# A drain and an earlier index copy in the gather loop of a graph network's neighbour sums

**Profiler page.** The page is one execution under the profiler, slowest core; times in us unless marked ns, Lnnn a source line. Parts: engine busy times, 40 slices in busy tenths (PEclk is TensorE's granted clock), DMA queues, the critical chain, the costliest instruction groups (busy, mean ns, idle before and its releaser), DMA issues. The chain is left out here.

```text
span 9582.4 us, 123266 instructions
## 1 busy us (share of the span) xinstructions
PE 6229.2 (65%) x26564; PEld 4706.3 (49%) x26565; DVE 4703.1 (49%) x10894; ACT 2951.7 (31%) x6917; POOL 5754.6 (60%) x6146
## 2 busy tenths in 40 slices
PE   8767777777777787885888655554444464454521
PEld 4345555555566676663887344443333343332321
DVE  6667777777777756785666311111111132221216
ACT  4344444444444411121222133333333211110100
POOL 2255555555555501777775777777777666666662
PEclk9888888998888898887999777777777787777765
DMA  3366666666666633332666344443333341121115
GB/s 131 112 201 185 186 184 184 186 187 185 185 185 186 182 94 112 95 88 80 201 193 182 106 120 118 119 120 102 100 100 100 96 132 41 43 45 37 44 29 173
DMA packets 668184, 1232.84 MB, mean 129 GB/s; under 512 B 168780, under 2 KB 417024, under 8 KB 667891
## 3 DMA queue, kind: packets, MB, share of 16 engines
q0 software_dynamic: 296176, 717.44, 27.3%
q1 hardware_dynamic: 344261, 473.72, 15.8%
q10 hardware_dynamic: 27580, 39.79, 1.2%
HBM read 1087.91 MB, written 150.62 MB: 129 GB/s over the span
## 5 line engine op out<-in xcount | busy, mean ns | idle before, releaser
L970 POOL DMA_INDIRECT e_kv<-KV,e_idx x1712 | 1622.0, 947 | 1219.7 <-PE e_psA L1087 700.8
L2558 POOL DMA_INDIRECT s_x<-XN,s_idx x1712 | 1622.2, 948 | 589.5 <-issue 500.4
L2616 PE MATMUL s_psA<-s_x,s_oh 128*128 128x257 f32 x1712 | 664.8, 477 | 1110.6 <-DMA s_x<-XN,s_idx 1019.4
L2958 POOL DMA_INDIRECT t_g<-G,t_idx x1024 | 1008.5, 985 | 480.5 <-issue 479.0
L2653 DVE TENSOR_TENSOR NS<-s_psA,NS 128x257 f32 x856 | 364.5, 426 | 1743.3 <-PE s_psA L2617 1743.1
L1646 POOL DMA_INDIRECT SD<-o_pay,o_pos x880 | 936.2, 1064 | 321.1 <-issue 269.0
L1071 PE MATMUL e_psQ<-QA,e_oht 128*128 x3424 | 992.1, 440 | 135.9 <-issue 78.5
L2616 PEld LDWEIGHTS s_psA<-s_x,s_oh 128*128 128x128 f32 x1712 | 403.5, 243 | 1223.1 <-issue 1150.6
L1071 PEld LDWEIGHTS e_psQ<-QA,e_oht 128*128 128x128 f32 x3424 | 713.4, 217 | 274.2 <-issue 156.9
L3091 PE MATMUL t_psH<-t_xT,t_w 128*128 128x512 f32 (+1 forms) x832 | 376.2, 614 | 683.0 <-ACT t_H L3076 570.6
L2617 PE MATMUL s_psA<-s_x,s_oh 128*128 128x257 f32 x1712 | 626.4, 453 | 0.0
(11 more groups left out here) (593 smaller groups left out, 11521.4 us busy)
## 6 DMA issues: line engine op xcount, KB each, us to landing
o_dbf<-DBF SPq DMA_DIRECT2D x128, 512.0 KB
f_w<-in_L_ffn_Wd_dram SPq DMA_DIRECT2D x57, 1024.0 KB
e_relb<-REL SPq DMA_DIRECT2D x107, 512.0 KB, 4.4
o_dlo<-DLO SPq DMA_DIRECT2D x128, 256.0 KB
e_kv<-KV,e_idx POOLq DMA_INDIRECT x1712, 3.7
s_x<-XN,s_idx POOLq DMA_INDIRECT x1712
YD<-t_y ACTq DMA_DIRECT2D x50, 512.0 KB, 2.7
h_yt<-YD SPq DMA_DIRECT2D x10, 2560.0 KB
```

The lines of the kernel that those rows point to most:

```text
L970: pool.indirect_dma_start(kv[:, s, t, :], None, k.KV, bass.IndirectOffsetOnAxis(ap=idx[:, s, t:t + 1], axis=0)).then_inc(kv_in[s][g], 16)
L2558: pool.indirect_dma_start(x[:, s, t, 0:C], None, k.XN2, bass.IndirectOffsetOnAxis(ap=idx[:, s, t:t + 1], axis=0)).then_inc(x_in[s], 16)
L2616: pe.matmul(psA[:, u % 4, 0:C + 1], oh[:, o, 2 * u, :], x[:, s, 2 * u, :], start=True, stop=False)
L2958: pool.indirect_dma_start(g[:, s, j, :], None, k.G, bass.IndirectOffsetOnAxis(ap=idx[:, s, j:j + 1], axis=0)).then_inc(g_in[s], 16)
```

**Old kernel.**

| what | us |
|---|---|
| median of three runs | 9584.1 (9582.19 to 9584.13) |
| the profiled execution's own time | 9584.0 |
| its span in the profile | 9582.4 |
| first to last gather of the neighbour sums (start times) | 5418.8 to 7651.4 |
| GpSimd busy, whole span | 5754.6 (60%) |
| TensorE busy, whole span | 6229.2 (65%) |
| VectorE busy, whole span | 4703.1 (49%) |
| GpSimd busy in 5440 to 6460 | 750.6 of 1020 |
| TensorE busy in 5440 to 6460 | 557.6 of 1020 |

**Task.**

```python
xn = _layernorm(x, axis=-1)
# inside _L1_gnn_ref(xn, src, dst, ...)
seg_sum = jax.ops.segment_sum(nodes[senders], receivers, num_segments=num_nodes)
counts  = jax.ops.segment_sum(jnp.ones_like(receivers, dtype=nodes.dtype), receivers, num_segments=num_nodes)
h_neigh = seg_sum / jnp.maximum(counts, 1.0)[:, None]
...
```

**Modification.** Each chunk's gathers are preceded by a drain of GpSimd. The copy of the index columns of chunk 0 stands ahead of the loop; that of chunk i + 1, with its wait on `agg_ps`, stands after the twelfth gather of chunk i. The wait for the copy (`idx_done`) stays ahead of the first gather, after the drain.

```diff
@@ -2550,11 +2550,17 @@
         def _(pool):
             pool.wait_ge(tables_in, 48)
 
-            def gather(i, s, own):
+            def columns(i, s):
                 at(pool, agg_ps, i - XS, CS, CS - 1)
                 pool.tensor_copy(idx[:, s, :], src_all[:, bass.ds(i * CT, CT)]).then_inc(idx_done, 1)
+            columns(0, 0)
+
+            def gather(i, s, own):
+                pool.drain()
                 at(pool, idx_done, i, 1, 0)
                 for t in range(CT):
+                    if t == CT * 3 // 4 and (not isinstance(i, int) or i + 1 < NCH):
+                        columns(i + 1, (s + 1) % XS)
                     pool.indirect_dma_start(x[:, s, t, 0:C], None, k.XN2,
                                             bass.IndirectOffsetOnAxis(ap=idx[:, s, t:t + 1], axis=0)).then_inc(x_in[s], 16)
             chunks(pool, gather)
```

**Estimate beforehand.** The prediction took the stage as bound by GpSimd's issue of gathers; drain 3.0, register wait 0.4 and copy 0.2 less 0.98 removed gave 2.6 us a chunk, taken as 2.4: 257 us slower, 9841 us, range 9785 to 9885.

**After the run.** The edit cost 2.5% of the run time.

| kernel | median us | runs | neighbour sums, first to last gather (one profile), us |
|---|---|---|---|
| before | 9584.1 | 8 (9580.0 to 9589.5) | 2232.6 |
| changed | 9823.8 | 8 (9812.5 to 9831.0) | 2469.0 |

The ratio is 1.0247, with a 95% interval of 1.0236 to 1.0258: 240 us slower. The profiled execution of the changed kernel spans 9828.7 us, 246.3 more than before. Of these 236.4 lie between the first and the last gather of the neighbour sums (5424.7 to 7893.7 against 5418.8 to 7651.4); 5.9 lie ahead of it and 4.0 behind it.

What follows compares the result with a forecast made beforehand.

Steps and rivals of the forecast that it cites:

- The stage passes GpSimd's time through: Neighbour sums: what GpSimd gains or loses per chunk passes straight to the end; stage 2233 us, 20.9 per chunk.
- 0.98 us of copy and wait per boundary: Between a chunk's last gather and the next chunk's first: 0.21 us of copy and 0.77 of waiting are removed.
- The copy costs 0.2 us where it now stands: Between gathers twelve and thirteen: the copy starts at once, nothing waits for it, 0.2 us added.
- The drain costs 3.0 us, by the later loop: At each chunk's head: 3.0 us per drain, from 191 us for some 63 drains in the loop with one per 16 gathers.
- half of the 0.77 us of register work: Behind the drain, a wait on a register follows: 0.4 us of the 0.77 comes back.
- The sum of 2.6 us a chunk, shaded to 2.4: Per chunk: 3.0 + 0.4 + 0.2 - 0.98 = 2.6 us, about 280 us over 107; 2.4 taken, 257 us.
- its two sums: Per chunk: 2.6 us (about 280 us), or 1.95 us (209 us) with a 2.73 us drain and register work hidden.
- The other side: At each chunk's head: gathers' work already done, drain nearly free, 83 us saved, 9501 us; chance of faster 0.05.

**Why the prediction was right.**

The kernel became 240 us slower, 2.5%; 257 us was forecast with a range of 201 to 301, and the way there was in the main the one that was forecast: GpSimd issues the gathers of the neighbour sums, that issue sets the stage's length, and a drain adds more to it per chunk than the moved copy takes away. The main cause of the measured loss is the drain. With the copy moved and no drain the kernel took 9502.1 us (0.9918 of before, 0.9902 to 0.9935) and the stage 2149.4 us; with the drain as well the stage took 2469.0, which is 320 us more, or 3.0 us a chunk. The drain alone, with the copy in its old place, made the stage 2505.2 us, 272.6 more than before, so beside a drain the copy's new place gives back only 36 us, and 83 without one. Several terms of the sum were wrong and their errors cancelled in part; how near it came is partly luck.

Point by point:

- *The stage passes GpSimd's time through.* Right. The gathers' idle time rose by 237.6 us, TensorE's at the head of its steps by 238.4 (209.8 of it put down to landing gathers), the stage by 236.4, the median by 240. A slip in the sum that led there: gathers busy and idle make 2212 us; the stage's 2233 need the 22 us of copies as well.
- *0.98 us of copy and wait per boundary goes.* Nearly right, and incomplete. 0.98 is the boundary of the loops; in straight-line code the gap behind the copy was 0.27 us and not 0.77, which makes 0.93 in the mean. And every fifth chunk had a further long gap of about 1.5 us behind the boundary, 23 us over the stage or 0.22 us a chunk, and it vanished too. The prediction looked at one boundary without one.
- *The copy costs 0.2 us where it now stands.* Mis-sized. It takes 0.20 us and the gap behind it is 0.16, but it replaces a gap of 0.30, so 0.07 us net.
- *The drain costs 3.0 us, by the later loop, and half of the 0.77 us of register work comes back behind it.* The sum, 3.4, was nearly right: the gap is 3.32 us in the mean. The parts were not, and that the sum fits is luck. The later loop's 3.0 is a mean that a few long gaps, two of them over 6 us, pull up; the median is 2.8. Here the gap is 3.2 us already in straight-line code, with constant waits as there. The difference is in the gathers: there the data lands 1.4 us after the last gather's record and the drain's record ends after 2.1 us, here 1.8 and 2.5. The loops add 0.1 us, not 0.4: most of the 0.77 is not register work but the 0.72 us from a wait that is an instruction of its own to the gather behind it, and behind a drain a gather takes those 0.72 us in any case.
- *The sum of 2.6 us a chunk, shaded to 2.4.* Measured 3.32 + 0.07 - 0.93 - 0.22 = 2.24 us, 237 us in 106 boundaries, of a stage difference of 236.4. For taking 2.4 the prediction gave no reason but that it lies between its two sums.
- *The other side: a drain that is nearly free, 9501 us.* It did not come. The kernel with the copy moved and no drain at all took 9502 us, but that this meets the figure is luck too: it was reached by saving 0.98 - 0.2 = 0.78 us a chunk and left out that an ordinary gap of 0.30 stays at the boundary; the saving was 0.93 - 0.30 - 0.07 + 0.22 = 0.78. Nor is a drain free where no gather is outstanding. With a drain put twice in a row the second cost 0.08 us, but behind a copy alone, at the head of the first chunk, the gap is 0.85 us with a drain and 0.27 without. By that my estimate for drains that find the gathers' work done is some 60 us over 106 boundaries, so about 9560 us.

Why a drain behind gathers takes 3 us although the trace shows GpSimd idle: the record of a gather ends before its work does. The Trainium skill, page "Perfetto Trace Analysis", section "DMA Instruction — SWDGE (GPSIMD)", says that the profiler's end of such an instruction is when the descriptors have been generated, not when the data has moved. The trace agrees: a gather's record is 0.95 us long, and its data is there 2.8 us after its start. The page "DMA: Bandwidth & Descriptors" of the Trainium skill, section "Anatomy of one DMA — SWDGE (gpsimd) path", puts the fixed part of such a DMA at about 2.0 us, mostly the confirmation that the last byte has landed; with 128 KB by its formula that makes an estimate of 2.3 us, against the 2.8 measured here.

The trace also divides the 3.3 us. Behind the end of the last gather's record the data lands after 1.8 us, the drain's own record ends after 2.5, and the next gather starts 0.72 us later, or 0.84 in loops, where register arithmetic and a wait already met take 0.12 first. The last part is not special to gathers that are outstanding: from the end of any instruction on which GpSimd's queue has to stop, drain or wait, to the start of a gather it is 0.72 us throughout, and 0.79 behind a drain with only a copy ahead. A copy starts sooner behind a drain (0.09 us, 0.31 in loops).

What stays open is what the drain waits for. It is not the landing: the drain's record ends 0.7 us after it behind sixteen gathers and 0.4 behind eight; and with a memset of 1.8 us put between the last gather and the drain, the record ended 1.4 us after the landing, which itself had not moved. So it is something that grows by 0.04 us a gather and that a memset delays by 0.7 us; whether it is work that GpSimd still does for the gathers, these runs do not show. Nor is the cause of the long gap at every fifth chunk known; it was there before and in the kernel that waits for landing, and in none of the others.

**What to carry to other kernels.**

Where GpSimd's issue of gathers sets the pace, its queue should not be made to wait for its own gathers. Here a drain, or a wait for the last gather's data, stopped the issue for 2 to 3 us each time, and eight gathers ahead of a drain cost nearly as much as sixteen. A small operation that the next gathers wait for belongs some gathers earlier: measured against the ordinary gap of 0.30 us, the same copy cost about 0.6 us more at the boundary and 0.07 four gathers ahead of it. When a change has two parts, price them one by one and together: here the whole was 2.5% slower and the one half alone 0.8% faster, and the copy's place was worth 83 us without the drain but 36 with it. And look for the record of an instruction that is never busy: the drain's own record shows where its 3 us go, which no difference of two kernels did.

**What the runs showed of the hardware.**

- A drain of GpSimd costs 0.08 us directly behind another one and about 0.6 behind a copy or a memset with no gather ahead. Behind eight gathers the gap to the next gather is 2.9 to 3.0 us, behind sixteen 3.2 to 3.4.
- A drain's record ends 2.5 us behind the last of sixteen gathers of 128 rows of 1 KB, 2.2 behind the last of eight, and 2.1 behind the last of sixteen of 96-byte rows. The data lands after 1.8, 1.8 and 1.4 us.
- A gather starts 0.72 us after a drain, or a wait that is an instruction of its own, on which GpSimd's queue had to stop. A wait that is part of the gather costs less: 0.27 us behind the copy, 0.26 behind a landing. Where the wait has long been met the gap is the usual 0.30 us in loops too.
- A gather of 128 rows of 1 KB is issued every 1.25 us (0.95 busy, 0.30 of gap) where nothing holds it up, in all eight kernels.
- Every eightieth gather in two of the kernels had a gap of 1.5 us ahead of it, twenty in all, always the second gather of a chunk.
